# Sharing the weighted rows of a graph attention pass among GpSimd, VectorE and ScalarE

### What does this kernel compute?

```python
p = jnp.exp(logits - m[dst])
denom = jax.ops.segment_sum(p, dst, num_segments=N_NODES)
alpha = p / denom[dst]
# x is the node table (N_NODES, 32); its rows are summed first, and Wl is applied to the sums:
out = jax.ops.segment_sum(alpha[:, :, None] * xl[src], dst, num_segments=N_NODES)   # xl = (x @ Wl).reshape(-1, H, C)
return out.mean(axis=1) + bias
```

### What was edited?

GpSimd makes the first six rows of each half. The seventh is made by VectorE with the same operands, right after the one-hot matrix of that half, and has a semaphore of its own. The waits on GpSimd's count are adapted: six instead of seven for each half.

```diff
@@ gpsimd @@
-                                    for v in range(u, min(u + STRIPS, HALF - 1)):
+                                    for v in range(u, min(u + STRIPS, HALF - 2)):
@@ scalar, hand_over @@
-                                act.wait_ge(s["w_ready"], 14 * j + (7 * h + 7))
+                                act.wait_ge(s["w_ready"], 12 * j + (6 * h + 6))
+                                act.wait_ge(s["w_dve"], 2 * j + (h + 1))
@@ tensor, products @@
-                                    if u < HALF - 1:
-                                        pe.wait_ge(s["w_ready"], 14 * j + (7 * h + u + 15))
+                                    if u < HALF - 2:
+                                        pe.wait_ge(s["w_ready"], 12 * j + (6 * h + u + 13))
+                                    elif u == HALF - 2:
+                                        pe.wait_ge(s["w_dve"], 2 * j + (h + 3))
                                     else:
                                         pe.wait_ge(s["w_act"], 2 * j + (h + 3))
@@ vector @@
-                        dve.sem_inc(s["w_ready"], 14)
+                        dve.sem_inc(s["w_ready"], 12)
+                        dve.sem_inc(s["w_dve"], 2)
@@ vector, open_half, after the one-hot matrix @@
+                            v = HALF - 2
+                            at = 2 * HEADS * (v % STRIPS) + HEADS * (v // STRIPS)
+                            dve.wait_ge(loaded2[h], 16 * j + 16)
+                            dve.wait_ge(s["al_ready"], 2 * j + (h + 1))
+                            dve.tensor_tensor(
+                                W[:, h, v, :].rearrange("p (k f) -> p k f", f=D),
+                                alpha[:, h, at:at + HEADS].unsqueeze(2).to_broadcast([P, HEADS, D]),
+                                xs[:, h, D * v:D * v + D].unsqueeze(1).to_broadcast([P, HEADS, D]),
+                                ALU.mult).then_inc(s["w_dve"], 1)
```

More of the change, by code:

```diff
@@ L1408, in build @@
         names = ("weights", "idx_ready", "st_ready", "xt_ready", "xt_out", "z_ready", "relu_done", "leaky", "scored", "lg_out",
-                 "chain", "act_done", "al_staged", "al_turned", "al_ready", "hot_ready", "w_ready", "w_act",
+                 "chain", "act_done", "al_staged", "al_turned", "al_ready", "hot_ready", "w_ready", "w_act", "w_dve",
                  "part_ready", "part_added", "products", "stored", "att_zeroed", "y_ready", "colsum", "peaked", "lowered", "raised",
```

### What does the profiler show before the change?

How to read it: one execution, slowest core, us unless ns; L and a number is a source line. 1 busy time by engine, 2 the same in 40 slices (tenths; PEclk the granted TensorE clock), 3 DMA queues, 4 the chain that set the end, 5 groups by cost and what they waited for, 6 DMA issues and landing times. The chain is left out here.

```text
span 10686.7 us, 219506 instructions
## 1 busy us (share of the span) xinstructions
PE 7578.6 (71%) x59621; PEld 5573.7 (52%) x59621; DVE 7037.2 (66%) x17925; ACT 2352.4 (22%) x6625; POOL 7058.2 (66%) x7472
## 2 busy tenths in 40 slices
PE   1677775999899995699945554875555685555487
PEld 1677775666444443466633333773333574333377
DVE  9899996777799996777733336863333883333686
ACT  0111111001122220001112222422222342222242
POOL 0677775677566660077747775977777795777597
PEclk9755555999555557799967777987777897777798
DMA  0110111111222221011123331003333002333100
GB/s 6 10 11 10 10 10 44 29 29 29 56 73 74 72 64 52 5 29 28 27 66 89 89 87 41 27 21 92 89 89 79 20 26 55 89 87 89 44 26 21
DMA packets 892203, 506.00 MB, mean 47 GB/s; under 512 B 601959, under 2 KB 837537, under 8 KB 891136
## 3 DMA queue, kind: packets, MB, share of 16 engines
q1 hardware_dynamic: 714658, 421.91, 14.2%
q0 software_dynamic: 170336, 83.53, 5.3%
q10 hardware_dynamic: 7166, 0.08, 0.2%
HBM read 437.13 MB, written 66.85 MB: 47 GB/s over the span
## 5 line engine op out<-in xcount | busy, mean ns | idle before, releaser
L1496 POOL DMA_INDIRECT xs<-node_table,idx x2448 | 2369.1, 968 | 1072.9 <-issue 776.5
L1158 POOL DMA_INDIRECT xs<-node_table,idx x1224 | 1237.4, 1011 | 1009.5 <-ACT idx L1168 603.9
L1558 DVE SCALAR_TENSOR_TENSOR act_z<-z,act_z 128x1024 f32<-128x1024 f32 x612 | 721.0, 1220 | 1762.5 <-ACT act_z L1524 1760.1
L1789 POOL TENSOR_TENSOR peak<-alpha,xs_again 128x256 f32<-128x256 f32 x2142 | 1520.4, 745 | 222.1 <-ACT alpha L1810 216.3
L1603 PE MATMUL xt<-ident,xs 128*32 128x128 f32 x4896 | 538.8, 390 | 1529.1 <-DMA xs<-node_table,idx 1320.1
L1854 PE MATMUL acc<-peak 128*128 128x128 f32 x9792 | 1318.4, 287 | 215.4 <-DVE sums L1876 209.8
L1854 PEld LDWEIGHTS acc<-peak 128*128 128x128 f32 x9792 | 1196.8, 192 | 332.7 <-DVE sums L1876 293.0
L1603 PEld LDWEIGHTS xt<-ident,xs 128*32 128x32 f32 x4896 | 418.2, 155 | 1775.6 <-issue 1540.2
L530 POOL DMA_INDIRECT records_by_destination<-recd_in,row_in x800 | 1071.4, 1339 | 367.9 <-issue 229.4
L973 POOL DMA_INDIRECT messages_by_source<-m_msgs,m_rows x816 | 785.5, 963 | 499.9 <-issue 313.1
L1876 DVE TENSOR_TENSOR sums<-sums,acc 128x256 f32 x2448 | 889.1, 414 | 249.6 <-PE acc L1854 246.6
(11 more groups left out here) (267 smaller groups left out, 12843.1 us busy)
## 6 DMA issues: line engine op xcount, KB each, us to landing
locb<-loc_rows SPq DMA_DIRECT2D x306, 512.0 KB
xs<-node_table,idx POOLq DMA_INDIRECT x3672
m_locb<-loc_rows SPq DMA_DIRECT2D x102, 512.0 KB
xwin<-node_table SPq DMA_DIRECT2D x2448, 16.0 KB
gathered<-xs SPq DMA_DIRECT2D x306, 128.0 KB
xs_again<-gathered SPq DMA_DIRECT2D x306, 128.0 KB, 2.1
srcb<-src_rows SPq DMA_DIRECT2D x408, 64.0 KB, 2.8
c_sent_in<-messages_by_source SPq DMA_DIRECT2D x4, 3366.0 KB, 21.7
```

The lines of the kernel that those rows point to most:

```text
L1158: pool.indirect_dma_start(out=xs[:, h, D * u:D * u + D], out_offset=None, in_=htab, in_offset=bass.IndirectOffsetOnAxis(ap=idx[:, h, u:u + ...
L1496: pool.indirect_dma_start(out=xs[:, h, D * u:D * u + D], out_offset=None, in_=htab, in_offset=bass.IndirectOffsetOnAxis(ap=idx[:, h, u:u + ...
L1789: pool.tensor_tensor(W[:, h, v, :].rearrange("p (k f) -> p k f", f=D), alpha[:, h, at:at + HEADS].unsqueeze(2).to_broadcast([P, HEADS, D]) ...
```

### What were the times without the change?

| what | value |
|---|---|
| median of 3 runs | 10690.22 us (10685.1 to 10693.19) |
| profiled execution, its own time | 10688.55 us |
| its span | 10686.7 us |
| PE busy | 7578.6 us (71%) |
| VectorE (DVE) busy | 7037.2 us (66%) |
| ScalarE (ACT) busy | 2352.4 us (22%) |
| GpSimd (POOL) busy | 7058.2 us (66%) |
| products of alpha and rows on GpSimd, L1789 | 2142 instructions, 1520.4 us busy |
| additions on VectorE, L1876 | 2448 instructions, 889.1 us busy, 249.6 us idle before them |
| matmuls, L1854 | 9792 instructions, 1318.4 us busy, 215.4 us idle before them |
| activations of the eighth row on ScalarE, L1821 | 2448 instructions, 549.5 us busy |

### Faster or slower?

The edit cost 1.8% of the run time.

| | before | after |
|---|---|---|
| median | 10690.13 us (4 runs, 10685.1 to 10693.19) | 10886.7 us (4 runs, 10885.6 to 10887.78) |
| profiled execution / its span | 10688.55 / 10686.7 us | 10887.78 / 10886.0 us |
| products on GpSimd, L1789 | 2142 | 1836 |
| products on VectorE, L1895 | none | 306 |

The change made the kernel slower: ratio 1.0184, 95% interval 1.0167 to 1.0202, or 196.6 us. Over 153 rounds (51 in each of three layers) that is 1.28 us a round.

The account below looks back on a forecast made before the run. The prediction read VectorE as full, like GpSimd, which would stop setting the round. Two VectorE products add 1.2 us, less 0.4 us given back: 0.8 us times 153 rounds, 122 us, so 10,810 us, range 10,700 to 10,885 us.

Parts of the forecast that it names:

- VectorE is full, its idle time is its own: Second attention pass: VectorE's idle 0.57 and 0.97 us a round is not a wait for TensorE; nothing fits into it.
- GpSimd stops setting the round: Second pass: GpSimd, without idle time, loses 2 x 0.57 us a round and gains two stalls of some 0.35 us.
- The two engines stall each other: GpSimd product meeting VectorE's one-hot comparison: 1.60 us instead of 0.61 alone; the second comparison took 0.37 us more.
- I take 0.6 us each, 1.2 us: VectorE's two added products a round: each about 0.33 us plus 0 to 0.48 us waiting behind a held-up GpSimd product.
- give back 0.4 us: VectorE's comparisons, each round: GpSimd with pauses holds them up less, which returns 0.4 us.

### Why was the prediction wrong, and where it was right?

The kernel got slower by 196.6 us (10690.1 to 10886.7), 1.84%. I had forecast 120 us, 10,810 us, with 10,885 us as the upper end.

The main cause of the slowdown is that VectorE, not GpSimd, sets the pace of this pass, and that each product given to it occupies it for 0.76 us instead of the 0.34 us that it takes alone. The product stood right behind the one-hot comparison. The comparison stalls a GpSimd product, and that one goes first when the comparison ends. With GpSimd's products left out of the changed kernel, VectorE's product fell from 0.84 to 0.42 us and the kernel to 17.0 us above the old one; with all work kept and the product moved behind the next addition, it fell to 0.50 us, and the kernel took 10701.6 us, 11.3 us above the old one (10690.3 us). So 185 of the 197 us hung on where the product stood. Split the other way, with GpSimd's products left out of both kernels the two products cost 94.6 us (10603.3 to 10697.8); the other 102 us are what the two engines stop each other more than before. About half of the 185 us is the product's own wait (0.66 us a round, some 100 us); most of the other half is that the comparisons stopped waiting too, and why they did was not tested.

- **VectorE is full, its idle time is its own: right.** The profile gives it as waiting for TensorE, 0.57 and 0.97 us a round. The trace has a register load of 0.597 us inside the gap, and the next tile was ready 0.7 us before its addition (one such tile at 10301.29 us, where I had put 10301.1). With the window starts taken as constants, 306 of these loads went, most of the idle time went with them, and the changed kernel became 178 us faster; some 55 us of that, however, came from comparisons that no longer waited. With GpSimd silent the idle times stayed as they were.
- **GpSimd stops setting the round: right, but it had hardly set it.** With one row in eight left out altogether, so that GpSimd was relieved and VectorE got nothing, the old kernel gained only 34.5 us; two GpSimd products of 0.57 us in each of 153 rounds would have been 175 us.
- **The two engines stall each other: right.** The Trainium skill says in "SBUF — State Buffer", section "SBUF: two separate sides", that GpSimd and a VectorE instruction with two SBUF inputs take a port pair as an exclusive lock for a whole instruction, against a GpSimd instruction that reads SBUF. The traces agree on who waits: the comparison and the product wait for GpSimd, and fall to 1.22 and 0.42 us with GpSimd silent; the additions, one input of which lies in PSUM, take 0.41 us either way. They differ a little on how long: a comparison issued with 0.48 us left of a GpSimd product waited 0.34 us, so the recorded product outlasts the wait by 0.14 us.
- **The size of VectorE's product, "I take 0.6 us each, 1.2 us": the step that failed.** The bounds held, 0.33 us plus 0 to 0.48 us of waiting behind the held-up GpSimd product, and then their middle was taken. But the wait is not spread over these bounds: 303 of 306 comparisons left a stalled GpSimd product behind, it went first and ended 0.47 to 0.48 us later, and 303 of 306 products took 0.83 us or more. The two products cost 2 x 0.76 = 1.52 us a round.
- **The comparisons wait less, as GpSimd has pauses, "give back 0.4 us": failed too.** Only 0.19 us came back. One of the two comparisons now falls into a pause of GpSimd, but it had waited only 0.08 us before. The other had waited most: GpSimd begins a product 0.14 us before it is issued, and it still takes 1.56 us, where it took 1.67.

With 1.52 - 0.19 = 1.33 us in place of 0.8 us a round, the same sum gives 10690 + 153 x 1.33 = 10,894 us, against 10,886.7 measured. The two errors went the same way, which put the time 1.7 us above the range.

### What carries over to other kernels?

An idle gap that falls before the same instruction in every round may be the engine's own register load; look for the load's own row before you fill the gap. Where two engines lock each other out, an instruction placed behind a long one of the same kind waits for whatever that one held up: put something between them that needs no lock, and count the wait in full, not at its mean. An engine without idle time is not proved to set the pace: take away part of its work first. And leaving out one piece of work also shifts when the engines meet, so what it gives back has to be taken apart row by row before it is put down to that piece.

### What did the runs show of the hardware?

Waiting for each other cost the engines as much as the moved work: GpSimd's products beside VectorE's cost 77.5 us in the old kernel and 179.6 us in the changed one, 102 us more, while the two VectorE products a round cost 94.6 us without GpSimd. A GpSimd product stalled by a comparison ended 0.47 to 0.48 us after it in 303 of 306 cases, in the old kernel and in the changed one; alone it takes 0.61 us. A comparison issued in the last 0.1 us of a GpSimd product did not wait (1.22 us). And a shift of VectorE's product by one addition also removed the waits of the comparisons, 0.36 us a round; the two engines then met at other points, and why was not tested.
